# One round for a visit's argument, exponent and message in a graph attention kernel, with a new bound in its exponent

### What does this kernel compute?

```python
z = einsum('ni,hid->nhd', layernorm(x), W)           # 4 heads of 64
es, ed = einsum('nhd,hd->nh', z, a_src), einsum('nhd,hd->nh', z, a_dst)
e = es[src] + ed[dst]
e = where(e >= 0, e, 0.01 * e)
ex = exp(e - segment_max(e, dst)[dst])
alpha = ex / segment_sum(ex, dst)[dst]
x = x + segment_sum(alpha[:, :, None] * z[src], dst).reshape(N, 256)
# then: x + layernorm(y + mixture of the top 2 of 16 experts of y), y = layernorm(x)
```

### What does the change do?

On VectorE the sum with the source term, the leaky step and the subtraction of the shift move into the round of the same visit's message, and the clamp at zero goes. On ScalarE the copy of a visit's source terms moves into the round of its exponent. In place of the clamp, each source term has the largest source term over all nodes and heads subtracted in ScalarE's copy, and the destination term has it added. TensorE's wait on a bank that is reused goes by the sum of the destination's terms and not by the finished argument.

```diff
+                step(nc.vector.tensor_reduce(tops[:, 0:1], spread_all[:, 0, 0:HEADS], AX.X, ALU.max))
+                step(nc.vector.tensor_scalar(tops[:, 1:2], tops[:, 0:1], -1.0, None, ALU.mult))
...
-                step(nc.vector.tensor_copy(nodes[:, :, 0:HEADS], esed[:, :, HEADS:SH]))
+                step(nc.vector.tensor_scalar(nodes[:, :, 0:HEADS], esed[:, :, HEADS:SH], tops[:, 0:1], None, ALU.add))
...
-                                                dest_sum[:, s % 4, :, HEADS:SH], ALU.subtract).then_inc(b_estep, 1)
-
-                    def e_clamp(v, s, r):
-
-                        dve.wait_ge(b_estep, 4 * v + 4)
-                        nc.vector.tensor_scalar(earg[:, s % 4, 0, :], earg[:, s % 4, 2, :], 0.0, None, ALU.min).then_inc(b_arg, 1)
+                                                dest_sum[:, s % 4, :, HEADS:SH], ALU.subtract).then_inc(b_arg, 1)
...
-                    written_out(VISITS, SR, [(e_sum, AHEAD), (look_up, AHEAD + 1), (e_add, AHEAD), (make_ST, 0), (e_lrelu, AHEAD),
-                                                       (accumulate, AHEAD + 1 + MSG_TO_ACC), (e_shift, AHEAD), (one_hot, AHEAD + 1),
-                                                       (e_clamp, AHEAD), (message, AHEAD + 1), (finish, None), (ahead, None)], steps=FINISH)
+                    written_out(VISITS, SR, [(look_up, AHEAD + 1), (e_add, AHEAD + 1), (make_ST, 0), (e_lrelu, AHEAD + 1),
+                                             (e_shift, AHEAD + 1), (accumulate, AHEAD + 1 + MSG_TO_ACC), (e_sum, AHEAD),
+                                             (one_hot, AHEAD + 1), (message, AHEAD + 1), (finish, None), (ahead, None)], steps=FINISH)
...
-                        nc.scalar.copy(es_edge[:, s % 4, :, :],
-                                       ring[:, bass.ds(slot, 1), :, D:ROW].rearrange("p o g h -> p (o g) h")).then_inc(b_es, 1)
+                        nc.scalar.activation(es_edge[:, s % 4, :, :], ring[:, bass.ds(slot, 1), :, D:ROW].rearrange("p o g h -> p (o g) h"),
+                                             ACT.Identity, bias=tops[:, 1:2]).then_inc(b_es, 1)
...
-                    written_out(VISITS, SR, [(open_group, AHEAD + 2), (locate, AHEAD + 3), (exponent, AHEAD + 3), (finish, None), (ahead, None)], steps=FINISH)
+                    written_out(VISITS, SR, [(open_group, AHEAD + 3), (locate, AHEAD + 3), (exponent, AHEAD + 3), (finish, None), (ahead, None)], steps=FINISH)
...
-                            pe.wait_ge(b_arg, v - SR + BANKED)
+                            pe.wait_ge(b_estep, 3 * (v - SR + BANKED - 1) + 1)
```

More of the change, by code:

```diff
@@ L245, in gnn_moe_kernel @@
         level = sb(graph, "level", [P, HEADS])
+        tops = sb(graph, "tops", [P, 2])
         npass_i = sb(graph, "npass_i", [P, 1], I32)
@@ L884, in _ @@
                         sp.wait_ge(b_back[i], 16 * len(range(i, NE, 2)))
-                    for done, total in ((b_group, GROUPS), (b_rows, PAIRS), (b_S, VISITS), (b_ST, VISITS), (b_dest, VISITS), (b_estep, 4 * VISITS),
+                    for done, total in ((b_group, GROUPS), (b_rows, PAIRS), (b_S, VISITS), (b_ST, VISITS), (b_dest, VISITS), (b_estep, 3 * VISITS),
                                         (b_arg, VISITS), (b_turned, NE), (b_turned_out, NE), (b_conv_ps, NE), (b_conv, NE), (b_p, VISITS), (b_msg, VISITS + 1), (b_sum, VISITS), (b_acc, VISITS), (b_es, VISITS),
@@ L985, in e_add @@
                         dve.wait_ge(b_es, v + 1)
-                        dve.wait_ge(b_estep, 4 * v + 1)
+                        dve.wait_ge(b_estep, 3 * v + 1)
                         nc.vector.tensor_tensor(earg[:, s % 4, 0, :].rearrange("p (g h) -> p g h", g=G),
@@ L990, in e_lrelu @@
                     def e_lrelu(v, s, r):
-                        dve.wait_ge(b_estep, 4 * v + 2)
+                        dve.wait_ge(b_estep, 3 * v + 2)
                         nc.vector.scalar_tensor_tensor(out=earg[:, s % 4, 1, :], in0=earg[:, s % 4, 0, :], scalar=SLOPE,
@@ L995, in e_shift @@
                     def e_shift(v, s, r):
-                        dve.wait_ge(b_estep, 4 * v + 3)
+                        dve.wait_ge(b_estep, 3 * v + 3)
                         nc.vector.tensor_tensor(earg[:, s % 4, 2, :].rearrange("p (g h) -> p g h", g=G),
                                                 earg[:, s % 4, 1, :].rearrange("p (g h) -> p g h", g=G),
-                                                dest_sum[:, s % 4, :, HEADS:SH], ALU.subtract).then_inc(b_estep, 1)
-                    def e_clamp(v, s, r):
-                        dve.wait_ge(b_estep, 4 * v + 4)
-                        nc.vector.tensor_scalar(earg[:, s % 4, 0, :], earg[:, s % 4, 2, :], 0.0, None, ALU.min).then_inc(b_arg, 1)
+                                                dest_sum[:, s % 4, :, HEADS:SH], ALU.subtract).then_inc(b_arg, 1)
                     settled = [0]
@@ L1267, in exponent @@
                             act.wait_ge(b_sum, v - MR + 1)
-                        nc.scalar.activation(msg[:, s % MR, :, D:ROW], earg[:, s % 4, 0, :].rearrange("p (g h) -> p g h", g=G),
+                        nc.scalar.activation(msg[:, s % MR, :, D:ROW], earg[:, s % 4, 2, :].rearrange("p (g h) -> p g h", g=G),
                                              ACT.Exp)
-                        nc.scalar.activation(psP[s % 2][:, 0:G * HEADS], earg[:, s % 4, 0, :], ACT.Exp).then_inc(b_p, 1)
+                        nc.scalar.activation(psP[s % 2][:, 0:G * HEADS], earg[:, s % 4, 2, :], ACT.Exp).then_inc(b_p, 1)
                     def finish(i):
```

### Where does the old version spend its time?

How to read it: one execution, slowest core, us unless ns; L and a number is a source line. 1 busy time by engine, 2 the same in 40 slices (tenths; PEclk the granted TensorE clock), 3 DMA queues, 4 the chain that set the end, 5 groups by cost and what they waited for, 6 DMA issues and landing times.

```text
span 2604.8 us, 59228 instructions
## 1 busy us (share of the span) xinstructions
PE 1832.6 (70%) x9402; PEld 1454.8 (56%) x9403; DVE 1808.5 (69%) x5683; ACT 889.2 (34%) x3459; POOL 1791.9 (69%) x1939
## 2 busy tenths in 40 slices
PE   6466666666666666666666666666666679999987
PEld 4355544454445444455455444555554569999975
DVE  6667777777777777686868778777777756533327
ACT  3444312212221212121222211554522245555547
POOL 6577777777777777777777776777777735555537
PEclk9788898888888898888888988888788889999998
DMA  9655555555555555555555554555555466665537
GB/s 346 184 155 150 157 155 147 147 150 144 155 139 153 149 151 147 147 153 144 145 155 151 146 137 129 145 138 140 135 146 142 130 188 197 205 201 168 154 118 257
DMA packets 219735, 416.59 MB, mean 160 GB/s; under 512 B 43062, under 2 KB 119649, under 8 KB 219019
## 3 DMA queue, kind: packets, MB, share of 16 engines
q0 software_dynamic: 87840, 243.68, 34.2%
q1 hardware_dynamic: 94408, 135.76, 17.4%
q10 hardware_dynamic: 37154, 33.83, 4.6%
HBM read 371.32 MB, written 40.45 MB: 158 GB/s over the span
## 4 chain that ended last, share of the span: by engine, by line
issue 22%; PE 19%; POOL 17%; DVE 14%; DMA 10%; SPq 6%; DVEq 4%; POOLq 2%; ACT 1%; ACTq 0%
POOL ring L909 16%; PE psHd L1604 7%; PE psYd L1617 7%; DMA ring<-z_table,src_idx 7%; DVE msg L1209 5%; DMA dst_bc<-dst_rows 3%; SPq L841 3%; PE psMb L1399 3%; SPq L842 2%; DVEq L1204 2%; POOLq L904 1%; DVE earg L997 1%; DVE earg L987 1%; DVE earg L1004 1%; DVE dest_sum L981 1%
## 5 line engine op out<-in xcount | busy, mean ns | idle before, releaser
L909 POOL DMA_INDIRECT ring<-z_table,src_idx x1553 | 1474.0, 949 | 522.8 <-issue 443.5
L1399 PE MATMUL psMb<-msg,S 128*128 128x260 f32 x3608 | 1121.9, 465 | 432.1 <-DVE msg L1209 431.6
L1399 PEld LDWEIGHTS psMb<-msg,S 128*128 128x128 f32 x3608 | 779.6, 227 | 595.9 <-DVE msg L1209 468.3
L1209 DVE TENSOR_TENSOR msg<-ring,psPb 128x1024 f32<-128x1024 f32 x451 | 547.0, 1213 | 0.0
L1261 ACT COPY es_edge<-ring 128x16 f32 x451 | 91.6, 203 | 1055.8 <-SPq L823 982.2
L987 DVE TENSOR_TENSOR earg<-es_edge,dest_sum 128x16 f32<-128x16 f32 x451 | 80.2, 178 | 333.9 <-ACT es_edge L1261 294.1
L975 DVE TENSOR_TENSOR S<-iota_f,psPb 128x512 f32<-128x512 f32 x451 | 306.5, 680 | 1.6 <-ACT psPb L1270 1.6
L1365 PEld LDWEIGHTS psEb<-node_thirds,ST 128*128 128x128 bf16 x1804 | 103.3, 103 | 291.2 <-issue 267.9
L969 DVE TENSOR_SCALAR ST<-dst_bc,iota_p 128x512 bf16 x451 | 174.9, 388 | 130.7 <-issue 126.7
L1365 PE MATMUL psEb<-node_thirds,ST 128*128 x1804 | 119.2, 178 | 179.3 <-DVE earg L1004 107.3
L1604 PE MATMUL psHd<-xT,w_sb 128*128 128x128 f32 x1728 | 214.2, 278 | 4.8 <-DVE xT L1704 4.8
(11 more groups left out here) (324 smaller groups left out, 1994.1 us busy)
## 6 DMA issues: line engine op xcount, KB each, us to landing
dst_bc<-dst_rows SPq DMA_DIRECT2D x202, 256.0 KB
w_all<-in_L_ffn_w_dram SPq DMA_DIRECT2D x60, 512.0 KB
ring<-z_table,src_idx POOLq DMA_INDIRECT x1553
side<-z_table SPq DMA_DIRECT2D x1280, 1.0 KB
b_sb<-in_L_ffn_b_dram ACTq DMA_DIRECT2D x108, 128.0 KB, 3.5
got<-pair_rows SPq DMA_DIRECT2D x48, 256.0 KB, 4.3
z_table<-z_out SPq DMA_DIRECT2D x49, 130.0 KB, 9.9
early_rows<-conv ACTq DMA_DIRECT2D x49, 130.0 KB
```

Source lines behind the costliest of these rows:

```text
L909: nc.gpsimd.indirect_dma_start(ring[:, s, c, :], None, z_table, bass.IndirectOffsetOnAxis(ap=at, axis=0)).then_inc(b_landed[s], 16)
L1209: nc.vector.tensor_tensor(msg[:, s % MR, :, 0:D].rearrange("p g (h d) -> p g h d", h=HEADS), ring[:, bass.ds(slot, 1), :, 0:D].rearrange(" ...
L1399: last = nc.tensor.matmul(psM[s % 2][:, 0:ROW], S[:, s % MR, c, :], msg[:, s % MR, c, :], start=c == 0, stop=c == G - 1)
```

### How long did it take before?

| what | value |
|---|---|
| time, median of 3 runs | 2613.42 us (2608.85 to 2614.85) |
| the profiled execution's own time | 2606.38 us |
| its span | 2604.8 us |
| TensorE matmul / VectorE / GpSimd / ScalarE busy, share of the span | 70% / 69% / 69% / 34% |
| first and last gather start in the edge stage | 98.4 and 2086.0 us |

### What happened to the run time?

New time over old: 0.9876, so faster.

The changed kernel takes 2579.2 us (2578.44 to 2580.34), against 2611.4 us before (each the median of four runs); the ratio is 0.9876, 95% interval 0.9859 to 0.9893. It is faster by 1.2%, and the forecast of 2583 us was 4 us off.

What follows compares the result with a forecast made beforehand. The prediction took GpSimd's gathers to bound the edge stage. From 2613 us it took 32 us of waits and 3 us of drain, and added 5 us for waits that stay: 2583 us, range 2564 to 2610.

Steps and rivals of the forecast that it cites:

- What bounds the stage: In the edge stage GpSimd bounds the kernel with 1,553 gathers, 946 ns each; it waits 71.1 us for VectorE's message.
- The sum: Of GpSimd's 71.1 us of waits, 39 us would be spent issuing anyway, which leaves 32 us to win.
- The drain: The edge stage was to drain perhaps 3 us earlier.
- Why the message was late: ScalarE's exponent stands behind the next visit's copy, which waits for the next landing; the slot would be freed 5 us sooner.
- Which slots were late: Some of GpSimd's waits for a ring slot would stay where a group has two visits, 5 us.
- The clamp: Its 196 ns a visit lies on VectorE, which has slack, and counts for little.
- The copy with a bias: On ScalarE it should cost what the copy costs.
- The way to the other side: Argument, exponent and message become a serial chain; VectorE stalls about 0.5 us a visit, giving about 2648 us; slower 0.12.

### Why was the prediction right, and where its steps missed?

The main cause: a visit's message no longer stands behind the landing of the next visit's group, and so a ring slot of GpSimd's gathers is freed earlier: 11.2 us after its group's last gather instead of 14.4 at the median for groups that are visited twice, 8.4 instead of 12.0 for the others. From the copy of a visit's source terms to the end of its message it took 8.5 us at the median before and 4.1 us after, and GpSimd's idle time among its gathers fell by 31.9 us, from 522.8 to 490.9 us. When GpSimd was made to wait for one message more in the changed kernel, and nothing else was changed, the time went from 2579 to 2647 us, over the 2608 of the kernel before.

- **What bounds the stage: right.** The prediction took GpSimd's gathers as the bound and capped the gain at what GpSimd waits for VectorE's message. The stage of the gathers became 27.8 us shorter and the span 27.7 us.
- **The sum: close, in part by luck.** It took 32 us from the waits, 71.1 us less the 39 us of issuing that would be due anyway, and gave 5 us back for waits that would stay: 27 us. The idle time among the gathers fell by 31.9 us. By the same reckoning the waits that stayed, 36.2 us in 93, leave 7.4 us, so that the waits give 24.7 us; the other 7 are idle time that the profile puts down to issuing, of which the longest single one fell from 2.1 to 0.7 us. Against that, the gathers' busy time rose by 4.1 us, which was not foreseen.
- **The drain: missed.** It gave 3 us to an earlier end of the stage; from the last gather to the end of the span 0.3 us were won (518.8 to 518.5 us).
- **Why the message was late: half right.** The prediction said that the exponent stands behind the copy of the next visit and so waits for the next landing, that this makes the message late, and that the slot would come free about four gathers, 5 us, sooner. The message did wait for the next landing, and the slot came free 3.2 to 3.6 us sooner. But in the kernel before it was VectorE's list that held the message, as the sum with the next visit's source terms stood ahead of it: VectorE waited 294.1 us there for copies, and 1.6 us for exponents. With VectorE's order put back alone and the exponent ahead of the next copy, the kernel took 2611 us and kept nothing of the gain. Once VectorE's order is the new one, the exponent's place counts: with ScalarE's order put back alone, VectorE waited 222.9 us for exponents in the middle of the stage, and the kernel took 2594 us, some 15 more than the changed one, and kept nearly two fifths of the gain.
- **Which slots were late: not foreseen as the main term.** The prediction had groups with two visits only as waits that would stay. Of 38 waits over 0.4 us at a group's first gather before, 29, with 41.0 of their 48.2 us, were for slots of the 48 groups that are visited twice. Such a slot was free 14.4 us after the group's last gather at the median (16.0 at the 90th percentile), while GpSimd takes about 15 us for the three groups between. Now it is 11.2 us (13.6), and 2 such waits are left.
- **The clamp: wrong.** The prediction said that its 196 ns lie on VectorE, which has slack, and count for little. That holds for the clamp as work: with an operation of its kind and size behind the message, which nothing waits for, the changed kernel took 2581 us, and VectorE's quick round (see below) grew by 0.08 us. It does not hold for the clamp as a link, which lengthens that round by 0.21 us. With the new order and the old bound, so that the clamp stands as a fourth step that waits for the third, the kernel took 2597 us (0.9956, 0.994 to 0.9973): the order alone wins about 11 us of the 32. Nor does the new bound win alone: with the order of before it took 2603 us (0.9982, 0.997 to 0.9994). The two parts are worth 0.4% and 0.2% alone and 1.2% together. How a link of 0.2 us a visit grows to some 18 us was not measured step by step; the slots of groups visited twice are free after 15.3 us at the 90th percentile with it, and after 13.6 us without, which puts them on either side of GpSimd's 15 us. It is no fixed cost a visit: in the profiled executions, at the 1,001st of the 1,553 gathers the two kernels are 4 us apart (1361.0 and 1356.6 us), at the last one 17 (2075.8 and 2058.6).
- **What stays open: the share of VectorE's shorter round.** The prediction did not reckon with it. In rounds in which VectorE waits for no other engine, a quick one (10th percentile) takes 3.15 us in the changed kernel, 3.46 before, 3.36 with the order alone and 3.39 with the bound alone. A VectorE that is through a visit sooner would catch up faster behind a group with two visits. At the same round of 3.15 us, ScalarE's order alone is worth some 15 us (2594 against 2579 us); how the rest of the gain divides between the earlier message and the shorter round, no run tells apart.
- **The copy with a bias: wrong, and harmless.** It was to cost what the copy costs. It takes 306 ns where the copy took 203. ScalarE is 37% busy and does not set the end.
- **The way to the other side did not come.** A stall of VectorE for ScalarE in each visit was the fear. VectorE waited 0.7 us in all for the exponent ahead of its one-hot tile: accumulating and summing stand between the argument and that tile, and cover the exponent.

### What carries over to other kernels?

Where a producer waits for a ring slot, compare the time from a load to the release of its slot with the time that the other slots give the producer, and look at the slow items (here the groups visited twice), not at the mean; an earlier release is worth what those items are over the edge. An engine whose list takes up the next item's input ahead of the current item's output holds the slot until that input has come, however idle the engine is: in the kernel before, VectorE sat idle 294 us for just that. When a pipelined chain is folded into one round, a small step that waits for its forerunner takes more of the round than it did among operations that it does not depend on (here 0.21 against 0.08 us), so look for a link to drop as well.

### What did the hardware show?

- A small VectorE operation costs by its neighbours. On 128x16 f32, a step that waits for the one before started 0.20 to 0.21 us behind it; an operation with no such wait was followed by the next 0.08 us after its own start, though it is recorded at 0.17 us.
  The Trainium skill, page "VectorE: DVE Perf Modes", section "The DRAIN you can't avoid", says that the next operation does not start until the pipe is empty, and that one that is not held starts earlier. This case's traces agree: behind the clamp of the kernel before, which the message does not wait for, the message started 0.08 us after the clamp's start, ahead of its end at 0.17 us.
- A bias from a column of SBUF made ScalarE's copy of 128x16 longer by 103 ns (203 to 306 ns).
  The Trainium skill, page "ScalarE: Activation LUTs", section "What ACT_TABLE_LOAD costs", gives 186 ns + 0.833 ns an element with immediate operands and about 93 ns more for each [128,1] operand; an estimate from these figures is 199 and 292 ns for the two, and this case's trace agrees within 14 ns.
- One of GpSimd's gathers took 946 to 949 ns at the median in all eight kernels, and 0.31 us went by until the next where it waited for nothing.
